# Cross-attention and mixture-of-experts layer: masks of the second score chunk written by VectorE, maxima behind the query projection, centring in interleaved order, gate columns of x in another PSUM bank

## The edit

`SEEDED` goes from 1 to 2. The mask of chunk 1 is copied into its PSUM bank by VectorE, at four fixed places in VectorE's step, and the mask matmul of that chunk is left out (but for the first quad of the first batch). On TensorE the query projection goes ahead of the transpose of the first maxima, and the two small matmuls of x with the gate go behind that transpose and write to the bank of the output projection, at columns it does not use; they have a semaphore of their own. On ScalarE the queries are read ahead of the maxima. On VectorE the residual is added ahead of the gate columns of x, and the centring becomes a `tensor_scalar` that goes over its row in interleaved order.

```diff
--- before.py
+++ after.py
@@ -41,7 +41,7 @@
 GROUPS = ((0, 0), (0, 1), (1, 0))
 MAX_ROW = 32 * len(GROUPS)
 MAX_SCALE = 32768.0
-SEEDED = 1
+SEEDED = 2
 PAIRS = P // (2 * DH)
 SCALE_K, SCALE_Q, SCALE_V = 64.0, 64.0, 64.0
 SCALE_SCORES = SCALE_K * SCALE_Q
@@ -385,6 +385,7 @@
         shared_bank = [ps[:, CHUNKS + r, :] for r in range(QUAD)]
         proj_bank = shared_bank[0:2]
         tail_bank = shared_bank[2]
+        gate_x_bank = tail_bank[0:T, WO_COLS:WO_COLS + EXPERTS]
         max_bank = [proj_bank[1][0:HPT, 0:T], scoreT_bank[CHUNKS - 1][0:HPT, 0:T]]
         seed_bank = scoreT_bank[2][:, 2 * P:2 * P + SEEDED * T]
         out_bank = ps[:, 7, :]
@@ -444,6 +445,7 @@
         xnT_ready = sem("xnT_ready")
         xnT_copied = sem("xnT_copied")
         queries_ready = sem("queries_ready")
+        gate_x_made = sem("gate_x_made")
         q_high_ready = sem("q_high_ready")
         q_low_ready = sem("q_low_ready")
         q_parts_ready = sem("q_parts_ready")
@@ -1038,7 +1040,7 @@
 
             def copy_queries_in(b):
                 act.wait_ge(xnT_ready, b + 1)
-                wait_count(act, queries_ready, b)
+                wait_count(act, gate_x_made, b)
                 nc.scalar.activation(xnT, proj_bank[1][:, 0:DT * T].rearrange("p (j t) -> p j t", j=DT),
                                      ACT.Copy).then_inc(xnT_copied, 1)
 
@@ -1090,10 +1092,10 @@
                     exponentials(st, 2, (0,))
                     seed_masks(st, 2)
                     exponentials(st, 2, (1, 2))
+                if st.exists(-1):
+                    queries_high(st.batch(-1))
                 if st.exists(0):
                     copy_maxima(st, 0, 0)
-                if st.exists(-1):
-                    queries_high(st.batch(-1))
                 if st.exists(-2):
                     normalize_queries(st.batch(-2), st.parity(-2))
 
@@ -1390,10 +1392,13 @@
                     for k in range(DT):
                         mm = pe.matmul(proj_bank[0][:, j * T:(j + 1) * T], wq_sb[:, k, j * P:(j + 1) * P],
                                        xnT[:, k, :], start=k == 0, stop=k == DT - 1)
+                mm.then_inc(queries_ready, 1)
+
+            def project_gate_of_x(st):
+                bank_free(st, 2, 2)
                 for k in range(DT):
-                    mm = pe.matmul(proj_bank[0][0:T, DT * T:DT * T + EXPERTS], xnT[:, k, :], gate_centre[:, k],
-                                   start=k == 0, stop=k == DT - 1)
-                mm.then_inc(queries_ready, 1)
+                    mm = pe.matmul(gate_x_bank, xnT[:, k, :], gate_centre[:, k], start=k == 0, stop=k == DT - 1)
+                mm.then_inc(gate_x_made, 1)
 
             def transpose_heads(st):
                 b = st.batch(2)
@@ -1465,10 +1470,12 @@
                     scores(st, 2)
                 if st.exists(1):
                     scores_transposed(st, 2, (1, 2))
+                if st.exists(-1):
+                    project_queries(st)
                 if st.exists(0):
                     transpose_maxima(st, 0, 0)
                 if st.exists(-1):
-                    project_queries(st)
+                    project_gate_of_x(st)
                 if st.exists(2):
                     project_attention(st)
 
@@ -1507,6 +1514,7 @@
             transpose_queries(opening)
             project_gate()
             pe.wait_ge(pair_keep_ready, 3)
+            project_gate_of_x(opening)
             pe.wait_ge(out_cleared, 1)
             for base in range(PEELED_FIRST):
                 step(Step(base))
@@ -1704,6 +1712,17 @@
                 dve.wait_ge(mask_ready, R_MASK_BIAS)
                 nc.vector.tensor_copy(mask_parts[:, 0:S], mask_bias).then_inc(mask_ready, 1)
 
+            def seed_masks(st, quad):
+
+                if quad < QUADS - 1 or st.exists(0):
+                    b = st.batch(1)
+                    if not st.in_loop and b == 0 and quad == 0:
+                        dve.wait_ge(b1_copied, 2)
+                    wait_apart(dve, probs_ready, UNITS * b + CHUNKS * quad + 2, dve_passed)
+                    nc.vector.tensor_copy(scoreT_bank[1][:, 0:QUAD * T].rearrange("p (h t) -> p h t", h=QUAD),
+                                          mask_seeds[:, 1].unsqueeze(1).to_broadcast([P, QUAD, T])
+                                          ).then_inc(mask_seeded[1], 1)
+
             def add_out_bias():
                 dve.wait_ge(out_bias_ready, 1)
                 dve.wait_ge(bvo_loaded, 16)
@@ -1728,17 +1747,17 @@
 
                 b, par = st.batch(-1), st.parity(-1)
                 dve.wait_ge(std_ready, b + 1)
-                wait_apart(dve, queries_ready, b + 1, dve_passed)
+                wait_apart(dve, gate_x_made, b + 1, dve_passed)
                 nc.vector.scalar_tensor_tensor(
                     out=gate_logits[:, bass.ds(b, 1), :].rearrange("p o e -> p (o e)"),
-                    in0=proj_bank[0][0:T, DT * T:DT * T + EXPERTS], scalar=std1[par], in1=gate_bias,
+                    in0=gate_x_bank, scalar=std1[par], in1=gate_bias,
                     op0=ALU.mult, op1=ALU.add).then_inc(gate_x_ready, 1)
 
             def first_gate():
 
                 dve.wait_ge(std_ready, 1)
-                dve.wait_ge(queries_ready, 1)
-                nc.vector.tensor_scalar(gate_logits[:, 0, :], proj_bank[0][0:T, DT * T:DT * T + EXPERTS], std1[0], None,
+                dve.wait_ge(gate_x_made, 1)
+                nc.vector.tensor_scalar(gate_logits[:, 0, :], gate_x_bank, std1[0], None,
                                         ALU.mult).then_inc(gate_x_ready, 1)
 
             def first_gate_bias():
@@ -1776,9 +1795,9 @@
             def centre(st):
                 b, par = st.batch(3), st.parity(3)
                 dve.wait_ge(ln2_rstd, b + 1)
-                nc.vector.scalar_tensor_tensor(
-                    out=row_tile[par][:, 0:D], in0=row_tile[par][:, D:], scalar=mv2[:, 0:1],
-                    in1=ln2.to_broadcast([T, D]), op0=ALU.subtract, op1=ALU.mult).then_inc(centred_ready, 1)
+                centred, rows = [row_tile[par][:, i * D:(i + 1) * D].rearrange("p (a b) -> p b a", a=2) for i in range(2)]
+                nc.vector.tensor_scalar(centred, rows, mv2[:, 0:1], ln2, ALU.subtract, ALU.mult
+                                        ).then_inc(centred_ready, 1)
 
             def divide_heads(st):
                 b = st.batch(2)
@@ -1801,6 +1820,9 @@
                 if not st.in_loop and b == 0:
                     dve.wait_ge(gate_bias_added, 1)
                 nc.vector.tensor_tensor(logits, tail_bank[0:T, D:WO_COLS], logits, ALU.add).then_inc(gate_added, 1)
+
+            def residual_stats(st):
+                b, par = st.batch(2), st.parity(2)
                 dve.wait_ge(x1_ready, b + 1)
                 nc.vector.bn_stats(st2, row_tile[par][:, D:]).then_inc(ln2_stats, 1)
                 wait_apart(dve, ln2_stats, b + 1, dve_passed)
@@ -1819,6 +1841,8 @@
                     keys_low(st.batch(-1), st.parity(-1), 0)
                 if st.exists(2):
                     divide_heads(st)
+                if st.exists(1):
+                    seed_masks(st, 0)
 
                 if st.exists(0):
                     row_maxima(st, 1)
@@ -1829,17 +1853,26 @@
                     centre(st)
                 if st.exists(-1):
                     keys_low(st.batch(-1), st.parity(-1), 1)
+                if st.exists(1):
+                    seed_masks(st, 1)
 
                 if st.exists(0):
                     row_maxima(st, 2)
+                if st.exists(1):
+                    seed_masks(st, 2)
                 if st.exists(-1):
                     queries_low(st.batch(-1))
+                if st.exists(2):
+                    add_residual(st)
+                if st.exists(-1):
                     gate_of_x(st)
                 if st.exists(2):
-                    add_residual(st)
+                    residual_stats(st)
 
                 if st.exists(0):
                     row_maxima(st, 3)
+                if st.exists(1):
+                    seed_masks(st, 3)
 
             split_weights(wk_loaded, 16, wk_parts, wk_in, SCALE_K, wk_split)
             queries_stats(0, 0, 0)
```

## The program it belongs to

```python
B, T, D, S, H, EXPERTS, F = 32, 112, 256, 375, 16, 8, 1024
q = layernorm(x) @ wq + bq;  k = ctx @ wk + bk;  v = ctx @ wv + bv      # 16 heads of 16
p = softmax(q @ k.T / 4 + mask * -1e9)                                   # [B, H, T, S]
x = x + (p @ v) @ wo + bo
n = layernorm(x)
xn = n * rsqrt(mean(n * n) + 1e-6) * rms_w
s = softmax(xn @ gate_w.T);  e = argmax(s)                               # one of 8 experts per token
out = x + s[e] * (silu(xn @ W1[e] + b1[e]) @ W2[e] + b2[e])
```

## The kernel as it stood

| what | value |
|---|---|
| median of 3 runs | 817.12 us (816.62 to 822.44) |
| profiled execution | 817.19 us, span in the trace 815.3 us |
| one step in the loop (quad 1's scores at 299.80 and 316.75 us) | 16.95 us |
| 220 to 300 us: PE, DVE, ACT, POOL busy in 80 us | 76.40, 57.62, 62.69, 57.83 us |
| granted TensorE clock, 60 to 540 us | 1.00 |
| L1319, mask matmuls, whole span | 257 |
| L982, ScalarE's mask writes, whole span | 127 |

### Its profile

The page is one execution under the profiler, slowest core; times in us unless marked ns, Lnnn a source line. Parts: engine busy times, 40 slices in busy tenths (PEclk is TensorE's granted clock), DMA queues, the critical chain, the costliest instruction groups (busy, mean ns, idle before and its releaser), DMA issues. The chain is left out here.

```text
span 815.3 us, 27612 instructions
## 1 busy us (share of the span) xinstructions
PE 737.2 (90%) x8106; PEld 511.9 (63%) x8107; DVE 556.4 (68%) x1821; ACT 506.4 (62%) x1224; POOL 570.1 (70%) x779
## 2 busy tenths in 40 slices
PE   4699999999999999999999999998329999999995
PEld 3466666666666666666666666665218777777773
DVE  4667767777677776777767777775556777677664
ACT  3277877778777787777877778777204333333241
POOL 4867776777677776777767777665437777777661
PEclk9799999999999999999999999999659999999999
DMA  5566555666556665667656677553152332323330
GB/s 167 171 164 189 168 149 168 178 187 188 144 165 176 187 192 168 177 189 201 203 169 176 190 201 205 145 158 94 62 213 68 80 87 83 84 83 84 79 75 13
DMA packets 99526, 119.78 MB, mean 147 GB/s; under 512 B 13989, under 2 KB 89679, under 8 KB 98960
## 3 DMA queue, kind: packets, MB, share of 16 engines
q1 hardware_dynamic: 92480, 105.96, 45.9%
q0 software_dynamic: 6160, 12.88, 5.5%
q10 hardware_dynamic: 832, 0.27, 0.2%
HBM read 83.81 MB, written 36.06 MB: 147 GB/s over the span
## 5 line engine op out<-in xcount | busy, mean ns | idle before, releaser
L1771 DVE CUSTOM_DVE_ANT_0 arena_b<-ps,arena_w 112x375 bf16<-112x375 f32 x512 | 250.5, 547 | 99.7 <-PE ps L1279 86.9
L968 ACT ACTIVATE arena_b<-ps 128x448 f32<-128x448 f32 (+1 forms) x320 | 165.1, 537 | 38.6 <-PE ps L1324 33.9
L1158 ACT ACTIVATE arena_b<-ps,b_sb 128x256 f32<-128x256 f32 (+1 forms) x168 | 63.0, 437 | 122.8 <-PE ps L1569 122.8
L1324 PE MATMUL ps<-arena_b 97*128 97x224 f16 x768 | 137.8, 260 | 0.0
L725 POOL TENSOR_TENSOR arena_w<-arena_w 128x448 f16<-128x448 f16 x64 | 65.3, 1042 | 62.7 <-ACT arena_w L1013 62.6
L1569 PE MATMUL ps<-arena_b,w_parts 128*128 128x256 f16 (+1 forms) x1008 | 103.7, 257 | 1.7 <-DVE arena_b L1971 1.6
L1324 PEld LDWEIGHTS ps<-arena_b 97*128 97x128 f16 x768 | 73.2, 99 | 38.5 <-issue 6.3
L1569 PEld LDWEIGHTS ps<-arena_b,w_parts 128*128 x1008 | 87.1, 98 | 15.4 <-issue 2.4
L1319 PE MATMUL ps<-arena_w 112*128 112x448 bf16 x257 | 92.3, 359 | 0.8 <-ACT arena_b L989 0.8
L1592 PE MATMUL ps<-arena_w,arena_b 128*128 x280 | 92.1, 379 | 0.0
L731 POOL TENSOR_TENSOR arena_b<-arena_b 128x512 f16<-128x512 f32 x64 | 55.8, 873 | 51.9 <-ACT arena_b L997 51.9
(11 more groups left out here) (213 smaller groups left out, 1442.3 us busy)
## 6 DMA issues: line engine op xcount, KB each, us to landing
arena_b<-k_spill SPq DMA_DIRECT2D x96, 192.0 KB, 3.5
arena_b<-in_L_ffn_W SPq DMA_DIRECT2D x64, 256.0 KB, 3.7
k_spill<-arena_b SPq DMA_DIRECT2D x32, 384.0 KB, 2.9
arena_b<-in_ctx SPq DMA_DIRECT2D x32, 375.0 KB, 3.5
arena_b<-q_spill SPq DMA_DIRECT2D x96, 112.0 KB, 3.7
arena_w<-in_x SPq DMA_DIRECT2D x64, 112.0 KB, 3.4
q_spill<-arena_w SPq DMA_DIRECT2D x32, 224.0 KB, 2.1
w_spill<-arena_b SPq DMA_DIRECT2D x16, 256.0 KB, 2.8
```

The source lines that it names most:

```text
L968: nc.scalar.activation(probsT[u % PROB_BUFFERS][0:n], scoreT_bank[c][0:n, 0:QUAD * T], ACT.Exp, scale=1.0 / SCALE_SCORES).then_inc(probs_r ...
L1324: mm = pe.matmul(scoreT_bank[c][:, 2 * i * T:2 * (i + 1) * T].rearrange("p (a t) -> p a t", a=2), k_stack[par][0:MAX_ROW + 1, r, quad // 2 ...
L1771: nc.vector.tensor_tensor_reduce(out=masked_scores[r % 2], in0=shared_bank[r][0:T, 0:S], in1=mask_bias, scale=-1.0, scalar=3.4e38, op0=ALU ...
```

## Measured

The kernel now needs 1.6% less time.

| kernel | median | ratio to before, 95% interval |
|---|---|---|
| before (4 runs) | 817.57 us (816.62 to 822.44) | |
| after (4 runs) | 805.38 us (802.62 to 807.70) | 0.984 (0.981 to 0.987) |

The kernel became faster by 12 us. The forecast was 788 us; that is 29 us of gain, so less than half of it came. The four runs of the kernel after are 802.62 and 803.73 us, at a mean granted clock of 0.970 and 0.966, and 807.04 and 807.70 us, at 0.962 and 0.961; between 60 and 540 us the clock was 1.00 in the profiled runs of every kernel here, so differences of a few us between kernels are read from the steps in that stretch as well as from the medians.

What follows compares the result with a forecast made beforehand. TensorE was taken to set the attention stage's pace, busy 76.4 of 80 us. A gain of 1.0 us a step over 30 steps, less a little at the ends, gave 788 us, 8 times in 10 between 774 and 806.

Steps and rivals of the forecast that it cites:

- 127 mask matmuls less are 127 x 0.19 = 24 us.: Attention stage, TensorE: 127 mask matmuls removed, each worth the 0.19 us until the next matmul starts, 24 us, not 46.
- The transpose's wait is worth 0.41 us a step, 13 us in all.: TensorE's wait for VectorE at the first maxima's transpose should vanish behind the query projection: 0.41 us, 13 us in 32 steps.
- The queries come half a microsecond earlier, so VectorE's wait for them shrinks.: Attention step: queries arrive half a microsecond earlier, shrinking VectorE's wait for them; no separate gain was given.
- A copy takes 0.55 us and fits mostly into VectorE's idle time.: VectorE: four 128x448 copies a step, 0.55 us each, 2.2 us together, mostly within about 0.75 us idle before first maxima.
- By quads 0.15, 0.25, 0.5 and 0.1 us, together 1.0 us a step.: Expected gain by quad in an attention step, 1.0 us together, less than the 1.15 us of matmul and stall.
- The way to the slower side: VectorE's copies behind late work delay transposed scores and maxima, 1.5 us a step against 1.15 gained: 828 us; slower: 0.05.

## Afterwards

### Why the prediction was wrong

The kernel went from 817.57 to 805.38 us, a gain of 12 us where 29 were forecast. The cause of the gain is that TensorE transposes the first row maxima behind the query projection instead of ahead of it: with that swap alone (on ScalarE too) the kernel took 798.09 us against 816.98, a gain of 19 us. A step of the attention loop has four quads of four heads, 0 to 3; an interval below is the time from the start of one quad's scores on TensorE to the start of the next quad's. The masks written by VectorE are worth nothing (alone: 817.81 against 817.33 us), and the gate columns in the other bank cost some of the gain back (moved alone, with VectorE's order for them and the new centring: 820.26 against 816.98 us).

- **"127 mask matmuls less are 127 x 0.19 = 24 us." This is the step that failed.** Their streaming time was read rightly (TensorE's busy time fell by 23 us), but it wasn't at the end of any wait. All of them are issued between a quad's scores and the next matmul that needs one of that quad's banks, and that one waits for a row maximum on VectorE. In quad 1 it is the key projection, which waits for the first head's: it started 1.20 us behind the scores before, 1.19 us after. Before the change its weight load already stood idle for 0.20 us, after it 0.37 us. With neither matmul nor copy in the kernel after, a step took 16.56 us, and with the matmul back 16.57 us. TensorE's 76.4 busy us of 80 had made it look as if anything taken from it would count.
- **"The transpose's wait is worth 0.41 us a step, 13 us in all." Right in kind, too small.** 0.41 us is the idle time that the matmul rows show ahead of the transpose (10.3 us over 25 steps). What its place cost is read from starts: the transpose needs the second head's maximum, the query projection only the first's, so the projection was held up by a wait that wasn't its own. It started 1.87 us behind the scores of quad 2 before, and 1.19 us behind them with the swap alone (means of 22 steps). These 0.68 us are what the interval from quad 2 to 3 lost with the swap alone (5.36 to 4.69 us), about 20 us in 30 steps. The weight-load rows of the transpose had 16.6 us, 0.66 us a step, but that they match is in part chance: with the swap the projection's weight loads still waited 0.20 us a step (4.9 us over 25).
- **"The queries come half a microsecond earlier, so VectorE's wait for them shrinks." Held.** ScalarE read them 3.33 us behind the scores of quad 2 before, 2.37 us in the kernel after; VectorE's wait for them, 35.6 us between 100 and 520 us, is no longer among the waits.
- **"A copy takes 0.55 us and fits mostly into VectorE's idle time." Held.** Its record is 620 ns, but where another instruction of VectorE follows at once, it starts 0.54 us behind it (300.26 to 300.80 us in the trace after). VectorE's wait for scores fell from 70.5 to 34 us. The cost on the path is 0.05 us a step between quads 0 and 1: 4.74 us in the three kernels with copies, 4.69 us in the five without. The Trainium skill, Vector Engine (DVE) Microarchitecture Reference, Rate slope and fixed cost, gives 1.0417 ns a column and about 75 ns an instruction after overlap; worked out for 448 columns that is an estimate of 542 ns. This trace agrees in the spacing, not in the record.
- **"By quads 0.15, 0.25, 0.5 and 0.1 us, together 1.0 us a step."** Measured were -0.05, 0.00, 0.47 and 0.01 us, together 0.43 us. The third came near by luck, with two errors against each other: 0.67 us from the swap, more than was counted, and 0.20 us lost to the gate columns, which was not.
- **The gate columns' new bank had no term in the sum.** It is the bank of the output projection, and in the changed program VectorE reads the columns behind residual and logits, which wait for that projection: the read moved to the end of the chain that the scores of quad 3 wait for. In every second step those scores started 0.45 us behind the read (up to 0.50 in others). The loop's body holds two steps; in one of them TensorE's wait for the columns is the first of its row of waits in the program as it ran, and that is the stalled one; in the other a single row stands behind it, and the scores start 0.19 us behind the read. With that wait put last in the source it was 0.14 us in both, and the kernel took 800.69 us against 805.38. The first scores also came 1.3 to 1.8 us later in all five kernels tried with the new bank (21.1 to 21.5 against 19.7 to 19.8 us). In the opening of the kernel after, ScalarE's reading of the next transposed input, ahead of the first scores, idles 2.65 us until the gate matmuls are done, which now stand behind other work; that this is the reason wasn't tried by itself. The Trainium skill, PSUM — Partial Sum Buffer, PSUM bank collisions raise a hardware error, says that two engines that use one bank and the same quarter of its partitions at once collide even at different columns, and that the hardware doesn't arbitrate. By that rule unused columns of a bank aren't free for an early reader; no run here shows a collision.
- **The way to the slower side, copies that hold up scores and maxima by 0.5 us each, did not come.** Centring took 529 ns instead of 494, off the path.

The account against before: 19 us from the swap, none from the masks, 6.5 us lost with the gate columns' move, VectorE's order for them and the new centring (804.62 us for the whole change with the mask matmul back and no copies, against 798.09 for the swap alone), of which 4.7 us came back with another order of TensorE's waits.

### What to carry to other kernels

A busy engine is not a chain: before a matmul is priced, find the next wait of its engine behind it. If that wait already idles, for another engine's latency, work taken out ahead of it only lengthens the idle; work put in ahead of it, here a projection that was needed anyway, is what shortens the step. Size a stall by how much earlier the work behind it could start, here 0.68 us, and not by the idle time of one row, here 0.41 us. And when a result moves to another PSUM bank, price the new place of its reader in its engine's order as well as the move.

### What the runs showed of the hardware

- The way from TensorE through VectorE and back kept its length under different loads. In quad 1 the key projection started 1.19 to 1.20 us behind the scores in all eight kernels; in the three whose rows were read it is 0.58 us from the start of the scores to the start of the maximum and 0.55 us for the maximum. In quad 0 it was 1.26 to 1.27 us in the five kernels without copies and 1.26 to 1.38 us in the three with them.
- The place of a late wait among the waits ahead of one instruction is worth time. The scores started 0.45 to 0.50 us behind the release with the late wait first of its row in TensorE's sequencer, 0.19 us with one row behind it (0.24 in some steps), and 0.14 to 0.15 us with it last.
- The same source lines can stand in another order in the program that runs: the two steps in the loop's body had the wait for the gate columns at different places of the row.
